# Windowed attention after a group normalisation: the first stage pools the own tiles and takes their statistics, four PSUM banks for the folded keys and values, two heads' keys moved by VectorE

## The edit

The first stage is rewritten. Each core loads its own 64 tiles and the 64 tiles of the image's other half, in pieces of 384 KB. VectorE records the statistics of the own tiles and pools them (the pooled keys of all 64 steps are kept, and the last six are pooled after the statistics). ScalarE takes the sum and the sum of squares of the other half's tiles, less a pivot that is the first tile's mean. The last ten own tiles that are loaded, 0 to 9, stay in their buffers for the loop, which loads the other 54 again.

In the loop, the folded keys and values have four PSUM banks in place of three; scores, keys and values, and the output share the first three. Six heads go in turns of four and two, in place of three and three, and the two waits inside these products are gone. The output's bias is added once in place of once a head. Two heads' folded keys are moved by VectorE, the other four by ScalarE. VectorE's order within a step differs, and there are new waits for the shared banks.

```diff
+P_S = 0
+P_K = 384
+P_O = 768
 P_T = 1536
 P_N = P_T
-P_K = 2048
-P_X = 2560
+P_X = 2048
+BANK = 512
 PX = 256
...
-KEY_TRIPLES, KEY_SLOTS = ((2, 0, 1), (4, 5, 3)), (0, 4, 1, 5, 2, 3)
-VALUE_TRIPLES, VALUE_SLOTS = ((0, 2, 3), (4, 5, 1)), (0, 1, 2, 4, 3, 5)
+TURNS = ((0, 1, 2, 3), (4, 5))
+KEY_SLOTS = (0, 4, 1, 5, 2, 3)
+def key_columns(h):
+    slot = KEY_SLOTS.index(h)
+    return P_X + PX * (slot + slot // 4)
+VALUE_SLOTS = (2, 4, 3, 5, 0, 1)
+BIASED = 0
+def value_columns(h):
+    return P_X + BANK * h if h < 4 else P_X + BANK * (h - 2) + PX
...
-            for i in range(CHUNKS):
-                k = i % STAT_BUFS
-                if i >= STAT_BUFS:
-                    sp.wait_ge(v_stat[k], i // STAT_BUFS)
-                sp.dma_start(stat_x[k][:], stat_source[i]).then_inc(s_stat[k], 16)
-                if i == CHUNKS - STAT_BUFS:
-                    load(0)
-            for n in range(1, AHEAD):
-                load(n)
+            def load_other(i):
+                k = i % OTHER_BUFS
+                if i >= OTHER_BUFS:
+                    sp.wait_ge(a_other[k], i // OTHER_BUFS)
+                sp.dma_start(other_x[k][:], others[i]).then_inc(s_other[k], 16)
+            def load_own(place):
+                n = OWN[place]
+                k = n % SLOTS
+                if n >= 2 * SLOTS:
+                    sp.wait_ge(v_bn, 2 * (place - SLOTS) + 2)
+                elif n < SLOTS:
+                    sp.wait_ge(v_bn, 2 * OWN.index(n + SLOTS * (first_loads(k) - 1)) + 2)
+                sp.dma_start(x_buf[k][:], x[n]).then_inc(s_x[k], 16)
+            done = 0
+            for place in range(STEPS):
+                for i in range(done, others_before(place)):
+                    load_other(i)
+                done = others_before(place)
+                load_own(place)
...
+            def halve(place):
+                n = OWN[place]
+                if place >= 2:
+                    dve.wait_ge(v_pool, place - 1)
+                view = x_buf[n % SLOTS][:].rearrange("p (w m n) -> p w m n", m=4, n=NK)
+                nc.vector.tensor_tensor(pool_half[place % 2][:], view[:, :, 0:2], view[:, :, 2:4],
+                                        ALU.max).then_inc(v_half, 1)
+            def quarter(place):
+                half = pool_half[place % 2]
+                dve.wait_ge(v_half, place + 1)
+                nc.vector.tensor_tensor(pooled[OWN[place]][:].rearrange("p n w -> p w n"), half[:, :, 0], half[:, :, 1],
+                                        ALU.max).then_inc(v_pool, 1)
+            def record(place):
+                n = OWN[place]
+                for s, cols in ((1, slice(0, TB)), (0, slice(TB, TX))):
+                    if place < EARLY:
+                        to = early[s][:, place]
+                    else:
+                        to = late[s][:, 3 + 6 * (place - EARLY):9 + 6 * (place - EARLY)]
+                    last = nc.vector.bn_stats(to, x_buf[n % SLOTS][:, cols]).then_inc(v_bn, 1)
+                return last
...
+            dve.wait_ge(s_other[0], 16)
+            for at, size in ((0, TOK), (TOK, TB)):
+                nc.vector.bn_stats(first_stats[:, at // TOK * 6:at // TOK * 6 + 6],
+                                   other_x[0][:, at:at + size]).then_inc(v_first, 1)
+            dve.wait_ge(v_first, 2)
+            nc.vector.bn_aggr(first[:], first_stats[:]).then_inc(v_first, 1)
+            dve.wait_ge(p_pivot, 1)
+            nc.vector.tensor_scalar(minus_pivot[:], acc(P_N, 1), -1.0, None, ALU.mult).then_inc(v_pivot, 1)
...
+            counts = (TOK * EARLY, TB * EARLY)
+            for place in range(STEPS):
+                n = OWN[place]
+                if place == SLOTS:
                     constants()
-                k = i % STAT_BUFS
-                dve.wait_ge(s_stat[k], 16 * (i // STAT_BUFS + 1))
-                for b in range(CHUNK // BN):
-                    last = nc.vector.bn_stats(stats[:, i * (CHUNK // BN) + b, :], stat_x[k][:, BN * b:BN * b + BN])
-                last.then_inc(v_stat[k], 1)
-            for k in range(STAT_BUFS):
-                dve.wait_ge(v_stat[k], CHUNKS // STAT_BUFS)
-            nc.vector.bn_aggr(part[:], stats[:].rearrange("p r s -> p (r s)")).then_inc(v_part, 1)
-            dve.wait_ge(v_part, 1)
-            dve.wait_ge(p_mean, 1)
-            nc.vector.tensor_copy(moments[:, 0:1], acc(P_N, 1)).then_inc(v_chain, 1)
-            dve.wait_ge(v_chain, 1)
-            nc.vector.tensor_tensor(deviation[:], part[:, 0:1], moments[:, 0:1], ALU.subtract).then_inc(v_chain, 1)
+                    for s in range(2):
+                        nc.vector.memset(late[s][:, 0:1], counts[s]).then_inc(v_early, 1)
+                dve.wait_ge(s_x[n % SLOTS], 16 * (n // SLOTS if n >= SLOTS else first_loads(n % SLOTS)))
+                if place < STEPS - LATE_POOLS:
+                    halve(place)
+                record(place)
+                if place < STEPS - LATE_POOLS:
+                    quarter(place)
+                if place == EARLY:
...
+                        dve.wait_ge(a_other[k], len(range(k, OTHERS, OTHER_BUFS)))
+                    nc.vector.tensor_reduce(moments[:, 2], sums[:], AX.X, ALU.add).then_inc(v_other, 1)
+            dve.wait_ge(v_early, 6)
+            dve.wait_ge(v_bn, 2 * STEPS)
+            for s in range(2):
+                nc.vector.bn_aggr(aggregate[:, s], late[s][:]).then_inc(v_chain, 1)
             dve.wait_ge(v_chain, 2)
...
+            def move_last_folded_keys(n):
+                dve.wait_ge(p_fk, n + 1)
+                if n >= 2:
+                    dve.wait_ge(p_s, n - 1)
+                to, given = folded_key_views(n)[1]
+                nc.vector.tensor_copy(to, given).then_inc(v_fk, 1)
...
+            for j in range(-2, STEPS + 3):
                 if inside(j - 3):
                     add_input(j - 3)
                 if inside(j):
                     maxima(j)
+                if inside(j + 1):
+                    move_last_folded_keys(j + 1)
                 if inside(j - 2):
                     low_probs(j - 2)
-                if inside(j + 4):
-                    pool_keys(j + 4)
+                if inside(j + 2):
+                    low_keys_values(j + 2)
                 if inside(j):
                     totals(j)
                     invert_totals(j)
-                if inside(j + 2):
-                    low_keys_values(j + 2)
...
+            act.wait_ge(v_pivot, 1)
+            for i in range(OTHERS):
+                b = i % OTHER_BUFS
+                act.wait_ge(s_other[b], 16 * (i // OTHER_BUFS + 1))
+                if i >= 2:
+                    act.wait_ge(a_other[(i - 2) % OTHER_BUFS], (i - 2) // OTHER_BUFS + 1)
+                for m, f in enumerate((ACT.Identity, ACT.Square)):
+                    unused = folded_k[m][:].rearrange("p h s k -> p (h s k)")[:, TX * (i % 2):TX * (i % 2) + TX]
+                    last = nc.scalar.activation(unused, other_x[b][:], f, bias=minus_pivot[:], accum_out=sums[:, m, i:i + 1])
+                last.then_inc(a_other[b], 1)
...
                 act.wait_ge(p_fk, n + 1)
                 if n >= 2:
                     act.wait_ge(p_s, n - 1)
-                nc.scalar.activation(folded_k[n % 2][:].rearrange("p h s (w n) -> p (h s) w n", n=NK),
-                                     acc(P_X, HEADS * PX).rearrange("p (s n w) -> p s w n", n=NK, w=WB),
-                                     ACT.Copy).then_inc(a_fk, 1)
+                to, given = folded_key_views(n)[0]
+                nc.scalar.activation(to, given, ACT.Copy).then_inc(a_fk, 1)
...
                     pe.wait_ge(v_kv, n)
+                if n >= 5:
+                    pe.wait_ge(v_y, n - 4)
                 operand = [(0, kh_a[k]), (1, kh_a[k]), (0, kl_a[k]), (2, k_b[k]), (3, k_b[k])]
-                for part in range(3):
+                for part in (1, 2, 0):
+                    if part == 0 and n >= 2:
+                        pe.wait_ge(v_max, n - 1)
                     cols = slice(128 * part, 128 * part + 128)
                     o = acc(P_K + 128 * part, KEYS)
+                    first = part == 1 or part == 0 and n < 2
                     for step, (s, t) in enumerate(operand):
-                        last = mm(o, wkv16[:, s, cols], t[:], start=part == step == 0, stop=part == 1 and step == 4)
+                        last = mm(o, wkv16[:, s, cols], t[:], start=first and step == 0, stop=part == 1 and step == 4)
...
                 pe.wait_ge(v_kv, n + 1)
                 if n:
                     pe.wait_ge(v_fv, 2 * n)
-                for turn, triple in enumerate(KEY_TRIPLES):
+                for turn in TURNS:
                     for part in range(2):
                         for step, (sw, sk) in enumerate(terms):
-                            for h in triple:
+                            for h in turn:
                                 rows = head_rows(h, 0)
                                 slot, at = (0, 0) if h < 4 else (2, 256)
```

(133 more changed lines are left out.)

90 lines of the change are left out of this document (39 added, 51 removed).

## The computation

```python
# x: (4, 256, 256, 192) f32; 32 groups of 6 channels; 8x8 windows; 6 heads of 32
def layer(x, Wq, bq, Wk, bk, Wv, bv, Wo, bo, rel_table):
    g = x.reshape(4, 256, 256, 32, 6)
    m, s = g.mean((1, 2, 4), keepdims=True), g.var((1, 2, 4), keepdims=True)
    v = ((g - m) / sqrt(s + 1e-5)).reshape(x.shape)
    v = roll(v, (-4, -4), axis=(1, 2))
    xw = v.reshape(4, 32, 8, 32, 8, 192).transpose(0, 1, 3, 2, 4, 5)      # windows
    xd = xw.reshape(4, 32, 32, 4, 2, 4, 2, 192).max(axis=(4, 6))          # pooled 2x2
    q = heads(xw.reshape(4, 1024, 64, 192) @ Wq + bq)                     # 64 queries
    k, val = heads(xd.reshape(4, 1024, 16, 192) @ Wk + bk), heads(xd... @ Wv + bv)   # 16 keys
    a = q * 32 ** -0.5 @ k.T + bias_of(rel_table)
    a = where(shift_mask, -inf, a)
    out = merge_heads(softmax(a) @ val) @ Wo + bo
    return x + roll(unwindow(out), (4, 4), axis=(1, 2))
```

## Where the time went without the edit

| | before |
|---|---|
| time, median of 3 runs | 643.16 us (638.02 to 649.9) |
| the profiled execution's own time, and its span | 644.49 us, 642.6 us |
| spans of the eight cores | 626.0 to 642.6 us |
| busy: PE, DVE, ACT, POOL | 441.9, 492.3, 276.2, 315.0 us |
| chain that ended last: PE, DMA, DVE | 66%, 18%, 9% |
| 20 to 176 us: busy PE, DVE, ACT; DMA share, GB/s | 8.91, 128.63, 0.11 us; 0.91, 313 |
| 300 to 400 us: busy PE, DVE, ACT, POOL; DMA share, GB/s | 99.33, 83.84, 64.16, 69.57 us; 0.80, 203 |

### Profiler output for the unedited kernel

The page is one execution under the profiler, slowest core; times in us unless marked ns, Lnnn a source line. Parts: engine busy times, 40 slices in busy tenths (PEclk is TensorE's granted clock), DMA queues, the critical chain, the costliest instruction groups (busy, mean ns, idle before and its releaser), DMA issues.

```text
span 642.6 us, 25016 instructions; the slowest of 8 cores (626.0 to 642.6 us)
## 1 busy us (share of the span) xinstructions
PE 441.9 (69%) x10476; PEld 356.8 (56%) x10476; DVE 492.3 (77%) x862; ACT 276.2 (43%) x514; POOL 315.0 (49%) x618
## 2 busy tenths in 40 slices
PE   0000000000468998998999999989999999989994
PEld 0000000000256886876888878878788877768874
DVE  2679987778736886885888888878888878848764
ACT  0000000000037664664666656656666566546651
POOL 6000000000277775765676776766767767655610
PEclk9999999999969999997999999999999999979996
DMA  8999999999107787886798887797777979786664
GB/s 241 324 348 343 334 342 341 345 338 339 50 1 160 197 199 183 214 207 162 189 219 217 213 221 193 205 224 182 208 211 201 227 195 212 169 205 154 174 160 138
DMA packets 81875, 141.04 MB, mean 219 GB/s; under 512 B 9570, under 2 KB 58980, under 8 KB 75620
## 3 DMA queue, kind: packets, MB, share of 16 engines
q1 hardware_dynamic: 80640, 138.45, 77.6%
q10 hardware_dynamic: 1124, 1.01, 0.6%
HBM read 76.50 MB, written 25.17 MB: 158 GB/s over the span
## 4 chain that ended last, share of the span: by engine, by line
PE 66%; DMA 18%; DVE 9%; issue 3%; POOL 1%; ACT 1%; SPq 1%; DVEq 0%; POOLq 0%
PE ps L565 62%; DMA stat_x<-stat_source 18%; DVE stats L387 5%; PE ps L670 4%; DVE part L391 1%; DVE folded_v L421 1%; SPq L200 1%; DVE x_buf L463 1%; ACT folded_v L531 1%; ACT folded_k L520 0%; POOL z_b L269 0%; DVE pl L457 0%; POOL pooled_b L269 0%; POOL z_a L269 0%; POOL pooled_a L269 0%
## 5 line engine op out<-in xcount | busy, mean ns | idle before, releaser
L520 ACT ACTIVATE folded_k<-ps 128x1536 f32<-128x1536 f32 x64 | 92.9, 1452 | 135.9 <-PE ps L565 135.9
L387 DVE BATCH_NORM_STATS2 stats<-stat_x 128x6 f32<-128x512 f32 x192 | 117.3, 676 | 33.8 <-DMA stat_x<-stat_source 33.6
L421 DVE TENSOR_TENSOR folded_v<-ps,folded_v 128x768 f16<-128x768 f32 (+1 forms) x128 | 91.0, 752 | 26.1 <-ACT folded_v L531 26.1
L507 ACT ACTIVATE kh_a<-pooled_a 128x128 f16<-128x128 f32 x64 | 19.9, 311 | 172.7 <-POOL pooled_b L269 172.7
L565 PE MATMUL ps<-ph,vw 96*128 96x64 f16 (+1 forms) x2048 | 90.5, 198 | 2.8 <-DVE pl L457 1.7
L531 ACT ACTIVATE folded_v<-ps 128x768 f16<-128x768 f32 (+1 forms) x128 | 76.3, 648 | 32.6 <-PE ps L565 32.6
L565 PEld LDWEIGHTS ps<-ph,vw 96*128 96x128 f16 (+1 forms) x2048 | 75.8, 106 | 25.0 <-issue 23.0
L565 PE MATMUL ps<-pl,vw 96*128 96x64 f16 (+1 forms) x1024 | 84.7, 196 | 0.0
L565 PE MATMUL ps<-part,same_group 128*128 128x1 f32 x2 | 0.6, 362 | 119.9 <-DVE part L391 119.9
L269 POOL TENSOR_SCALAR pooled_a<-pooled,rstd,shift 128x128 f32<-128x128 f32 x64 | 29.0, 453 | 107.1 <-DVE pooled L433 107.1
L313 POOL TENSOR_TENSOR rstd<-spread,power 128x2 f32<-128x2 f32 x1 | 0.7, 720 | 155.8 <-DVE spread L403 155.8
(11 more groups left out here) (104 smaller groups left out, 1110.6 us busy)
## 6 DMA issues: line engine op xcount, KB each, us to landing
stat_x<-stat_source SPq DMA_DIRECT2D x48, 1024.0 KB, 22.0
vw<-folded_v SPq DMA_DIRECT2D x384, 96.0 KB, 3.6
x_buf<-x SPq DMA_DIRECT2D x64, 384.0 KB, 6.1
y<-x_buf SPq DMA_DIRECT2D x64, 384.0 KB, 4.3
wkv<-Wkv ACTq DMA_DIRECT2D x1, 384.0 KB, 13.0
wq<-Wqt ACTq DMA_DIRECT2D x1, 256.0 KB, 16.5
wo<-Wo ACTq DMA_DIRECT2D x1, 192.0 KB, 8.1
out_bias<-out_bias_hl ACTq DMA_DIRECT2D x8, 0.4 KB, 6.5
```

Of the source, the lines that this page charges most:

```text
L387: last = nc.vector.bn_stats(stats[:, i * (CHUNK // BN) + b, :], stat_x[k][:, BN * b:BN * b + BN])
L421: nc.vector.tensor_tensor(t[:, heads, 1], view, t[:, heads, 0], ALU.subtract).then_inc(v_fv, 1)
L507: nc.scalar.activation(kh_a[k][:], pooled_a[k][:], ACT.Copy)
L520: nc.scalar.activation(folded_k[n % 2][:].rearrange("p h s (w n) -> p (h s) w n", n=NK), acc(P_X, HEADS * PX).rearrange("p (s n w) -> p s ...
```

## Measured

Slower: a run takes 2.4% more time than it did.

The changed kernel takes 657.9 us (median of 4 runs, 654.66 to 659.95) beside 641.93 us for the kernel before on the same chip: a ratio of 1.0244, 95% interval 1.02 to 1.0289. It is slower, by about 16 us.

What follows compares the result with a forecast made beforehand. It took DMA loading of the image to bound the first stage, until about 160 us, and TensorE the 64-step loop. From 643 us, 3 us more in the first stage and 22 us less in the loop gave 624 us, range 600 to 640.

Steps and rivals of the forecast that it cites:

- First stage, "3 us more": Image loading and statistics, before the loop: late start, shorter aggregation and longer chain together were to add 3 us.
- The late start: First stage: ScalarE waits for the pivot behind GpSimd's longer constant list, and loads stand still with five buffers; 5 us.
- The bytes stay the same, so the DMA floor stays: First stage's loads: still 50.3 MB, so the time set by the DMA's pace was to stay unchanged.
- strongest case against itself: VectorE's order keeps the step's length, late start and smaller transfers cost 15 us: 658 us; slower by over 2% had 0.08.
- The aggregation, "about 5 us less": End of the first stage: the aggregation of 5.37 us was to fall to under 1 us.
- the chain, 3 us more: First stage, behind the aggregation: more small steps were to add about 3 us.
- 0.35 us per step, 22 us: Loop of 64 steps: 0.5 us saved on TensorE less 0.1 to 0.2 us of waits leaves 0.35 us, 22 us in all.
- TensorE's 0.5 us from bias products and row waits: Each loop step: five of six bias products go, about 0.3 us, and two row waits of 0.17 us.
- 0.1 to 0.2 us back: Each loop step: loss because transposes wait for low halves behind VectorE's move, and bank waits tie maxima to keys and values.
- 64 x 0.35: Loop: the gain of 0.35 us per step was multiplied by all 64 steps, giving 22 us.
- VectorE's relief: Each loop step: VectorE loses pooling, 0.55 and 0.50 us, and gains a move of about 0.6 us.
- 110 us had been estimated: First stage: ScalarE's two passes, about 1.7 us per tile for 64 tiles, were to fit under the DMA.

## Review

### Why the prediction was wrong

It said 624 us, 2.8% faster; it is 657.9 us, 2.4% slower. The main cause is the first stage, which ends 14.3 us later (183.8 us for 169.5 us, medians of the cores), and in it the late pivot. The loop, which was to bring 22 us, brought at most 4 us after it: from the end of the first stage to the end of the kernel 463.1 us for 466.9 in the medians of the cores, 466.1 when the change was profiled again, and no gain on the slowest core (472.6 us for 472.2). With the first stage changed and the loop left as it was, the kernel took 659.5 us beside 646.1. Of the 34 us between the forecast and the time, the loop's missing gain is some 18 to 22 us and the first stage 11 us. Two terms failed: 3 us for the first stage, and 0.35 us of gain in each of 64 steps.

**First stage, "3 us more": mis-sized.** Its terms:

- *The late start, estimated at 5 us*: right in kind, and the largest term. Statistics and loads waited for a pivot that came at 23.6 us though its tile was there at 7.1 us, because TensorE waited for all of GpSimd's constants. With the two matrices it needs built first, the pivot came at 10.0 us, the stage ended 9.6 us sooner, and the kernel took 646.9 us beside 658.8 us for the change and 645.0 us for the kernel before on the same chip: 11.8 of 13.7 us. A pivot of zero ended the stage 8.6 us sooner. This one wait is the main cause of the measured slowdown.
- *"The bytes stay the same, so the DMA floor stays"*: a term put at nothing, and it failed. The bytes stay, the packets do not. Rows of 3072 bytes ran the full DMA engines at 325 GB/s, rows of 8192 bytes at 341. The kernel before, given rows of 3072 bytes, ended its statistics 6.7 us later. The Trainium skill, page DMA: Bandwidth & Descriptors, section Specifications, gives 512 bytes as the least size for line rate. The traces differ from it by this 5% at six times that size, and the measurement decides. The prediction had smaller transfers only in its strongest case against itself.
- *The aggregation, "about 5 us less", and the chain, 3 us more*: from the last statistics to the root it takes 4.8 us for 8.2, a gain of 3.3 us where 2 us were put. But 3.19 us of aggregation were moved ahead of the last tiles, where VectorE is busy 19.82 of 20 us and is itself the limit. What that costs was not tested by itself.

The late start (8.6 to 9.6 us) and the packets (6.7 us) less 3.3 us are 12.0 to 13.0 of the 14.3 us. This sum takes the packets' 6.7 us from the kernel before, whose DMA engines are full to the end of its statistics. In the changed kernel they are full until 150 us and busy 78% from there on, at VectorE's pace; so what the packets cost there was not measured by itself, and the rest is put down to that tail by argument alone.

**Loop, "0.35 us per step, 22 us": right in direction for the undisturbed step, too large, and then lost.**

- *TensorE's 0.5 us from bias products and row waits*: it was 0.226 us in folding the keys and 0.367 us in folding the values, 0.59 us.
- *"0.1 to 0.2 us back" for the low halves behind the move*: the wait was named and mis-sized. It is 0.42 us in each step, because VectorE's copy of two heads' keys stands ahead of the low halves in its list. With the low halves first it was gone, from the root to the end the kernel took 456.6 us for 463.1 to 466.5, and the kernel was at 1.0056 of the kernel before where the change was at 1.0206 to 1.0244. So this order cost the loop 6 to 10 us. The earlier pivot and this order were not run together.
- *The step as the unit, "64 x 0.35"*: the undisturbed step fell from 6.54 to 6.30 us, and 64 x 0.24 would be 15 us. The mean step of a core fell only from 6.82 to 6.77 us, and it was 6.84 us when the change was profiled again. This is the larger miss of the prediction. TensorE stops within its blocks for its own instructions, each time until 1.3 to 1.6 us after a packet of 16384 bytes in the instruction queue has ended. From 235 to 600 us these stops cost 11.1 us per core before and 20.5 us after. Two more kernels with the old loop have 11 and 12 us, three more executions with the new one 21 to 22 us, and the one with the low halves first, whose step is freer still, 26.5 us. The extra 9.4 us stand against 0.21 us x 58 steps, 12 us. The Trainium skill, page Runtime: NRT & Kernel Launch, section Instruction fetch mechanics, says that each sequencer refills its instructions in 16 KiB blocks by a DMA queue of its own, and that the cost of a block's border is mostly hidden. The packets agree with the first. The second holds here by count: behind 50 of a core's 68 blocks in this stretch no product stopped. But the other 18 cost 20.5 us in 365. That the stops grow because the same instructions are run through in less time is inferred from the order of these kernels; no run changed the fetch alone.
- *VectorE's relief*: the prediction set 1.05 us of pooling that VectorE loses against a move of about 0.6 us (0.69 us measured). It was worth nothing. Without pooling and without the move the undisturbed step stayed at 6.50 us: VectorE was not what held it.

The case against itself, "the first stage loses 15 us to its late start and to smaller transfers; then it takes 658 us", named what happened in the first stage. That its number is so near is partly luck: it gave the loop nothing because VectorE's order would keep the step as long as it was, but the undisturbed step did become shorter, 6.30 us for 6.54, and what was left of the gain went mostly to the stops. In the sum itself the DMA term stood at zero and the late start at 5 us, though GpSimd was busy 11.07 of the first 20 us before, and the change adds two matrices to its list (16.14 us after).

### What to carry to other kernels

Ask of a stage bound by transfers when its first consumer can start, and which list of another engine stands before it: a constant that one product needs should be built first and waited for by itself. Count packets and their size, not bytes alone. And measure a gain on the undisturbed step, on the mean and on the slowest core separately: here the undisturbed step fell by 0.24 us, the mean by 0.05 us at most, and the slowest core gained nothing.

### What the runs showed of the hardware

- Packets of 3072 and 8192 bytes took 0.151 and 0.382 us on a DMA engine: 16 engines give 325 and 341 GB/s when all are busy.
- TensorE, with 159 loads and 159 products in a step of 6.3 us, stopped 146 times on eight cores in 365 us behind some 540 packets of 16384 bytes of its instructions, without a branch in the program, for about 1.1 us each.
- An activation over 128 x 768 with a sum took 0.92 us and was followed by a read of the accumulator of 0.19 us, which overlaps its end by 0.09 us: 64 tiles in two passes kept ScalarE busy 118.5 us with the activations, where 110 us had been estimated.
